# Two-layer decoder on one core: one block up to the wide attention, row scales of the quantised layer by halves

**Profile.** The page is one execution under the profiler, slowest core; times in us unless marked ns, Lnnn a source line. Parts: engine busy times, 40 slices in busy tenths (PEclk is TensorE's granted clock), DMA queues, the critical chain, the costliest instruction groups (busy, mean ns, idle before and its releaser), DMA issues. The chain is left out here.

```text
span 464.8 us, 10855 instructions
## 1 busy us (share of the span) xinstructions
PE 407.5 (88%) x4215; PEld 279.7 (60%) x4215; DVE 335.6 (72%) x731; ACT 296.5 (64%) x554; POOL 189.8 (41%) x155
## 2 busy tenths in 40 slices
PE   5999788988956677989998789999999999999992
PEld 2466325565633463768866535745668778888871
DVE  4488798667976985365718549978987787777786
ACT  1798686639956753777766358957885655665640
POOL 6662394445311801353613066157411115455411
PEclk9999999999986788999999989999999999999998
DMA  3741000000000000200000030000000242331101
GB/s 109 191 130 34 0 0 3 0 2 1 3 2 0 0 1 7 67 10 20 20 8 8 8 96 2 3 1 3 3 2 1 49 142 99 96 96 47 45 1 47
DMA packets 23374, 15.76 MB, mean 34 GB/s; under 512 B 9541, under 2 KB 22042, under 8 KB 23322
## 3 DMA queue, kind: packets, MB, share of 16 engines
q1 hardware_dynamic: 22488, 14.69, 10.9%
q10 hardware_dynamic: 834, 0.37, 0.3%
HBM read 14.49 MB, written 0.56 MB: 32 GB/s over the span
## 5 line engine op out<-in xcount | busy, mean ns | idle before, releaser
L382 POOL TENSOR_TENSOR Kx<-KT,head_of 128x1024 f32<-128x1024 f32 x32 | 60.4, 1897 | 38.8 <-PE psum L893 25.7
L757 DVE TENSOR_REDUCE mx<-psum 128x16 f32<-128x1024 f32 x32 | 39.1, 1223 | 21.8 <-PE psum L893 21.6
L2176 DVE TENSOR_TENSOR psum<-psum,sg 128x512 f32<-128x512 f32 x48 | 33.2, 698 | 21.3 <-PE psum L1566 11.9
L2140 ACT ACTIVATE sg<-psum 128x512 f32<-128x512 f32 x48 | 28.4, 597 | 21.6 <-PE psum L1566 21.2
L605 ACT ACTIVATE Pr<-Pr 128x512 f32<-128x512 f32 x64 | 36.8, 624 | 5.8 <-DVE Pr L766 4.3
L1564 PE MATMUL psum<-XH,WH 128*128 128x512 f32 x96 | 38.3, 399 | 0.2 <-DVE XL L852 0.2
L1565 PE MATMUL psum<-XL,WH 128*128 128x512 f32 x96 | 37.9, 395 | 0.0
L1566 PE MATMUL psum<-XH,WL 128*128 128x512 f32 x96 | 37.9, 395 | 0.0
L2146 ACT ACTIVATE PH<-psum 128x512 fp32r<-128x512 f32 x48 | 28.6, 596 | 11.9 <-DVE psum L2176 11.9
L619 ACT ACTIVATE PT<-psum 128x512 f32<-128x512 f32 x64 | 34.7, 596 | 1.8 <-PE psum L917 0.4
L917 PE MATMUL psum<-identf,Pr 128*128 128x128 f32 x256 | 34.0, 275 | 1.9 <-ACT Pr L605 1.2
(11 more groups left out here) (352 smaller groups left out, 1053.4 us busy)
## 6 DMA issues: line engine op xcount, KB each, us to landing
weight<-routing_rows SPq DMA_DIRECT2D x8, 512.0 KB, 4.5
We<-in_L_ffn_wg_dram SPq DMA_DIRECT2D x8, 192.0 KB, 2.4
We<-in_L_ffn_wu_dram SPq DMA_DIRECT2D x8, 192.0 KB, 2.5
We<-in_L_ffn_wd_dram SPq DMA_DIRECT2D x8, 192.0 KB, 3.9
QKr<-in_L_attn_w_qkv_dram SPq DMA_DIRECT2D x32, 32.0 KB, 1.9
ffw<-in_L_attn_ff_w_dram SPq DMA_DIRECT2D x2, 256.0 KB, 3.0
C<-in_ctx_dram SPq DMA_DIRECT2D x1, 512.0 KB, 4.5
bw<-in_L_ffn_w_dram SPq DMA_DIRECT2D x2, 256.0 KB, 3.7
```

The lines of the kernel that those rows point to most:

```text
L382: return pool.tensor_tensor(ch["Kx"][:, t % 2, :, :], ch["KT"][:, tile_cols(t)].unsqueeze(1).to_broadcast([P, 8, P]), ch["head_of"][:, :]. ...
L757: dve.tensor_reduce(mx[:, s, :], scores_of(s), AX, ALU.max).then_inc(max_done, 1)
L2176: dve.tensor_tensor(psum[:, HC + c, :], psum[:, HC + c, :], sg[:, c, :], ALU.mult).then_inc(prod_done, 1)
```

**Old kernel.**

| | us |
|---|---|
| median of 3 runs (lowest, highest) | 462.72 (462.27, 463.15) |
| the profiled execution's own time | 466.63 |
| its span | 464.8 |
| busy: TensorE / VectorE / ScalarE / GpSimd | 407.5 / 335.6 / 296.5 / 189.8 |
| granted TensorE clock, share of full speed | 0.966 |

**Task.**

```python
def act_quant(x):
    scale = 127.0 / jnp.clip(jnp.max(jnp.abs(x), axis=-1, keepdims=True), 1e-05)
    return jnp.clip(jnp.round(x * scale), -128, 127) / scale

x = _layernorm(x + _L0_xattn_ref(x, ctx_1024, ...))          # cross attention, 16 heads
h = depthwise_conv1d(bit_linear(x, w1).transpose(0, 2, 1), conv_w, conv_b).transpose(0, 2, 1)
x = _layernorm(x + bit_linear(jax.nn.silu(h), w2))           # bit_linear rounds its rows with act_quant
x = _layernorm(x + _L1_attn_ref(x, L1_attn_w_qkv, L1_attn_w_o))   # 16 wide heads of 64 per pair of sequences
```

**Modification.** The first three blocks become one; the clear of semaphores with the empty block now stands behind the wide attention, ahead of the last block. Semaphores of stages that are done are cleared by GpSimd amid the cross attention. The row scales of the quantised layer are found by halves, the first half's in the cross attention, ahead of the norm's last four tiles on VectorE. The statistics of the norm behind the quantised layer are taken between its last row sums. That norm's five products without a use behind all its transposes become three between its halves. The wide attention begins with the first half's projection and two value tiles.

```diff
+    def rows(self, dve, ch, half):          # class RowScale
+        tiles = slice(half * TH, (half + 1) * TH)
+        self.own(dve, dve.tensor_reduce(self.amax[:, 0, tiles], self.x[:, tiles, :], AX, ALU.max,
+                                        apply_absolute_value=True))
+        self.inverses(dve, 0, tiles)
+        self.steps(dve, ch, 0, tiles)
+    def clear(self, pool):                  # class Retired
+        self.nc.clear_and_free_semaphores(self.sems)
+        pool.memset(self.ch["clear_pad"][:, :], 0.0).then_inc(self.cleared, 1)
...
 # norm, tensor engine
-                    pe.wait_ge(stats_done, 1)
+                    if given is None:
+                        pe.wait_ge(stats_done, 1)
+                    else:
+                        half_ready(pe, after, 1)
...
-                for _n in range(fill):
+                    for _n in range(fill if half == 0 else 0):
...
 # attend, GpSimd and VectorE
+            if retired is not None:
+                pool.wait_ge(scores_done, 1)
+                pool.wait_ge(max_done, 1)
+                pool.wait_ge(exp_done, 1)
+                retired.clear(pool)
...
+            if between is not None:
+                dve.wait_ge(applied, TH)
+                between(dve)
             apply_last(dve)
...
 # quantized_ffn, VectorE
-            for half in range(2):
-                half_ready(dve, after, half)
-                own(dve.tensor_reduce(amax[:, 0, half * TH:(half + 1) * TH], x[:, half * TH:(half + 1) * TH, :], AX, ALU.max,
-                                      apply_absolute_value=True))
-            inverses(0, slice(0, NT))
-            steps(0, slice(0, NT))
-            dve.wait_ge(back_done, 1)
-            for half in range(2):
-                for t in range(half * TH, (half + 1) * TH):
-                    dve.wait_ge(x_rounded, t + 1)
-                    dve.tensor_scalar(xs[:, t, :], xs[:, t, :], -ROUND, back[:, 0, t:t + 1], ALU.add, ALU.mult)\
-                        .then_inc(x_scaled, 1)
-            low(0)
+            dve.wait_ge(retired.cleared, 1)
+            scale.rows(dve, ch, 1)
+            dve.wait_ge(back_done, 2)
+            for t in range(NT):
+                dve.wait_ge(x_rounded, t + 1)
+                dve.tensor_scalar(xs[:, t, :], xs[:, t, :], -ROUND, back[:, 0, t:t + 1], ALU.add, ALU.mult)\
+                    .then_inc(x_scaled, 1)
+                if t == TH + 1:
+                    low(0)
             low(1)
...
             add_tile(3)
-            for t in range(TH, NT):
-                add_tile(t)
-            dve.wait_ge(added, NT)
+            for t in range(TH):
+                statistics(t)
+            add_tile(4)
+            head.variance(dve, 0)
+            add_tile(5)
+            statistics(4)
+            statistics(5)
+            add_tile(6)
+            statistics(6)
+            add_tile(7)
+            statistics(7)
+            head.variance(dve, 1)
...
 # wide_attention, tensor engine
-            project_both(0)
+            pe.wait_ge(*split_ready)
+            project(0, 0, (0,))
             for t in range(2):
                 project_values(0, t)
+            project(0, 0, (1,))
+            project(0, 1)
             scores(0)
...
 # decoder
-        with joined_stages(nc, ch, clear=True):
-            rows = quantized_ffn(nc, ch, X, R)
-            norm(nc, ch, R, X, XH, after=rows, spare=0, low=XL, fill=5, table=ACT.Exp)
-
-        wide_attention(nc, ch, ins["L1_attn_w_qkv"], ins["L1_attn_w_o"], X)
-        wide.close()
+            rows, head, split_ready = quantized_ffn(nc, ch, X, R, scale, retired)
+            _, parts = norm(nc, ch, R, X, XH, after=rows, spare=0, low=XL, fill=3, table=ACT.Exp, head=head)
+            wide_attention(nc, ch, ins["L1_attn_w_qkv"], ins["L1_attn_w_o"], X, parts, split_ready)
+        wide.close()
...
-        with joined_stages(nc, ch):
+        with joined_stages(nc, ch, clear=True):
```

More of the change, by code:

```diff
@@ L236, in load_inputs, with __init__, statistics, variance @@
     return later, ((x_in0, 16), (x_in1, 16)), (copies, copies_ready)
+class NormHead:
+    def __init__(self, nc, ch, src, eps):
+        s = ch.norms % 2
+        ch.norms += 1
+        self.src, self.eps = src, eps
+        self.stats, self.mv, self.rstd, self.var = (ch[n][:, s] for n in ("nstats", "nmv", "nrstd", "nvar"))
+        self.stats_done, self.agg_done, self.var_done, self.root_done = stage_semaphores(
+            nc, ch, "stats_done", "agg_done", "var_done", "root_done")
+    def statistics(self, dve, t, ready):
+        dve.wait_ge(*ready)
+        dve.bn_stats(self.stats[:, t, :], self.src[:, t, :]).then_inc(self.stats_done, 1)
+    def variance(self, dve, half):
+        for t in range(half * TH, (half + 1) * TH):
+            dve.wait_ge(self.stats_done, t + 1)
+            dve.bn_aggr(self.mv[:, t, :], self.stats[:, t, :]).then_inc(self.agg_done, 1)
+        dve.wait_ge(self.agg_done, TH * (half + 1))
+        part = slice(half * TH, (half + 1) * TH)
+        dve.tensor_scalar(self.var[:, part], self.mv[:, part, 1], self.eps, None, ALU.add).then_inc(self.var_done, 1)
@@ new lines, with __init__, own, inverses @@
+class Retired:
+    def __init__(self, nc, ch, sems):
+        self.nc, self.ch, self.sems = nc, ch, list(sems)
+        (self.cleared,) = stage_semaphores(nc, ch, "cleared")
+    def clear(self, pool):
+        self.nc.clear_and_free_semaphores(self.sems)
+        pool.memset(self.ch["clear_pad"][:, :], 0.0).then_inc(self.cleared, 1)
+        self.ch.current = [a for a in self.ch.current if not any(a is b for b in self.sems)]
+class RowScale:
+    def __init__(self, nc, ch, x):
+        self.x, self.count = x, 0
+        self.amax, self.inv, self.back = ch["amax"], ch["inv"], ch["back"]
+        self.chain, self.scale_done, self.back_done = stage_semaphores(nc, ch, "chain", "scale_done", "back_done")
+    def own(self, dve, ins):
+        ins.then_inc(self.chain, 1)
+        self.count += 1
+        dve.wait_ge(self.chain, self.count)
+    def inverses(self, dve, m, tiles):
+        amax, inv = self.amax[:, m, tiles], self.inv[:, m, tiles]
+        self.own(dve, dve.tensor_scalar(amax, amax, 1e-5, None, ALU.max))
+        self.own(dve, dve.reciprocal(inv, amax))
+        dve.tensor_scalar(inv, inv, 127.0, None, ALU.mult).then_inc(self.scale_done, 1)
+    def steps(self, dve, ch, m, tiles):
+        dve.tensor_scalar(self.back[:, m, tiles], self.amax[:, m, tiles], ch["wmean"][:, m:m + 1], 1.0 / 127.0, ALU.mult,
+                          ALU.mult).then_inc(self.back_done, 1)
+    def rows(self, dve, ch, half):
[4 more added lines that the diff above has]
+        self.steps(dve, ch, 0, tiles)
@@ L240, in norm @@
 def norm(nc, ch, src, dst, featT=None, gain=None, shift=None, eps=1e-5, out=None, after=None, spare=None, low=None,
-         sums=None, ahead=False, turn_halves=(0, 1), project=None, behind=None, fill=0, table=None):
+         sums=None, ahead=False, turn_halves=(0, 1), project=None, behind=None, fill=0, table=None, head=None):
     psum, par = ch["psum"], ch["params"]
     with ExitStack() as st:
-        s = ch.norms % 2
-        ch.norms += 1
-        stats, mv, rstd, var = (ch[n][:, s] for n in ("nstats", "nmv", "nrstd", "nvar"))
@@ L254, in norm @@
-        stats_done, agg_done, var_done, root_done, normed = stage_semaphores(
-            nc, ch, "stats_done", "agg_done", "var_done", "root_done", "normed")
+        given = head
+        if head is None:
+            head = NormHead(nc, ch, src, eps)
+        stats, mv, rstd, var = head.stats, head.mv, head.rstd, head.var
+        stats_done, agg_done, var_done, root_done = head.stats_done, head.agg_done, head.var_done, head.root_done
+        (normed,) = stage_semaphores(nc, ch, "normed")
@@ L298, in _ @@
                 total(0)
-            statistics(0)
+            if given is None:
+                statistics(0)
             if ahead:
@@ L307, in _ @@
             else:
-                statistics(1)
+                if given is None:
+                    statistics(1)
                 if not ahead:
@@ L342, in _ @@
                     mm.then_inc(turned, 1)
-                for _n in range(fill):
-                    pe.matmul(psum[:, spare, :], ch["identb"][:, :],
-                              ch["causal"][:, :].unsqueeze(1).to_broadcast([P, 8, S]), start=True, stop=True)
+                    for _n in range(fill if half == 0 else 0):
+                        pe.matmul(psum[:, spare, :], ch["identb"][:, :],
+                                  ch["causal"][:, :].unsqueeze(1).to_broadcast([P, 8, S]), start=True, stop=True)
                 if behind is not None:
@@ L376, in _ @@
                 sp.wait_ge(stored, 32)
+    if low is not None:
+        return (normed, TH, 0), (low_kept, 1, 0)
     return (normed, TH, 0), (feat_kept, 1, 0) if project is None else (proj_kept, 1, 0)
@@ L481, in attend @@
```

(69 more changed lines are left out.)

2 lines of the change are left out of this document (1 added, 1 removed).

**Outcome.** Run time went down by 0.73%.

The changed kernel takes 460.77 us (median of 15 runs, 458.48 to 463.90); the kernel before, run in turn with it, takes 463.74 us (462.16 to 467.29). The ratio is 0.9927, 95% interval 0.9901 to 0.9953: about 3.4 us faster. Two further timings of the same changed kernel gave 0.9964 (0.9934 to 0.9994) and 0.9912 (0.9880 to 0.9944), so 2 to 4 us.

A forecast was written before the change was run, and what follows sets the result against it. No engine was taken as saturated: one chain through VectorE, ScalarE and TensorE counts in full. The forecast wrote 462.72 - 3.7 - 3.3 + 1.3 = 457.4 us, with 8 chances in 10 between 455.2 and 460.6 us.

The forecast's parts named there:

- The entry into the quantised layer: From cross attention's end into the quantised layer: gap removed, reduction moved ahead, rounding partly hidden; about 3.7 us won.
- the meeting and the early table load: Before the quantised layer's first reduction: the 1.83 us gap where VectorE meets the others goes; ScalarE's table load becomes idle-time work.
- the halves: Row scales by halves: 0.69 us of reduction moved ahead, about 1.6 us of rounding hidden, less 0.4 us of delay.
- The norm: Norm behind the quantised layer: statistics between row sums let applying start 1.8 us earlier.
- From the norm to the first projection: Fewer products without a use and no block's end before the first projection; 1.5 us net won.
- The block's end moved behind the wide attention: Behind the wide attention: clear and empty block lengthen the 0.51 us gap to one like 1.83 us; costs 1.3 us.
- The way to slower: TensorE enters the wide attention at the lower clock for its first 14 us; adds about 7 us, 464 us; slower: 0.07.
- The step that failed: Wide attention after its start: the sum held no term for a change in its length.

The follow-up runs named there:

- a kernel that differs from before only behind that stretch: The kernel before with the fourth pair's probabilities normalised ahead of the split needing the late load, on GpSimd: 465.33 us, 1.0016 of before.

**Why the prediction was right and where it was not.**

**Main cause of the measured gain.** The kernel is faster because one chain that nothing overlaps, from the cross attention's last tiles to the wide attention's first projection, got shorter: from the root of the cross attention's norm to that projection it took 46.57 us in two traces of before, in which TensorE had the lower clock for part of the last row sums, and 44.55 us in a third, of a kernel that differs from before only behind that stretch, where the clock there was full. In the changed kernel it took 38.77 us with the lower clock there and 37.03 and 37.51 us with the full one. At like clock that is 7.0 to 7.8 us less, and 7.0 us were forecast. The kernel is faster by only 2 to 4 us (ratios 0.9912 to 0.9964 in three timings); in the traces the wide attention behind the chain takes 82.9 to 86.1 us in place of 81.0 us, and the block's end behind that 1.97 us in place of 0.51 us.

**The entry into the quantised layer, 3.7 us forecast.** It measured 3.7 to 4.2 us (12.02 us down to 7.81, 8.33 and 8.34 us). The parts were not as forecast: with the meeting of engines taken away but the row scales found for all eight tiles at once, the entry took 10.95 us, so the meeting and the early table load bring 1.07 us and not 1.83 us, and the halves bring 2.6 to 3.1 us and not 1.9 us. The gap itself did shrink from 1.83 to 0.23 us in that kernel; some 0.5 us of it are lost again behind it, for from the first rounding to the first tap sum it takes 7.42 us in place of 6.95 us. There the first half's low part now stands ahead of the last two tiles' scaling on VectorE, so that TensorE turns those two later; that this is the whole loss was not tested.

**The norm, 1.8 us forecast for its statistics.** From the first row sum to the first applied tile it measured 2.0 us with the lower clock in the row sums on both sides (6.71 us in place of 8.74 us) and 1.9 us with the full clock on both sides (5.49 us in place of 7.41 us). The 3.25 us between 8.74 and 5.49 us hold 1.3 us of clock.

**From the norm to the first projection, 1.5 us forecast.** It measured 2.09 us (5.32 us down to 3.23 us) against the two traces of before in which the five products without a use took 2.34 us, and 1.41 us against the one in which they took 1.24 us at the full clock (4.64 us down to 3.23 us). The three new ones ran at the full clock: 0.81 us for all three, where 0.47 us apiece were forecast. With the wide attention put back into a block of its own this stretch took 4.63 us.

**The block's end moved behind the wide attention, 1.3 us of cost forecast.** It measured 1.46 us. What hangs on it was not forecast: TensorE is idle there for 2.87 us in place of 1.40 us, and in two of the changed kernel's three traces the last block then begins at a granted clock of 0.79; in the third it stays at 1.00, and the last block takes 197.4 us and not 198.4 to 199.1 us. The kernel before shows both cases too, 0.79 with 199.05 us and 1.00 with 197.14 us.

**The way to slower.** The forecast's rival, the lower clock in the wide attention's first 14 us, did not come: from its first projection at 174.9 us to 195 us of the changed kernel's first trace the clock is granted at 1.00. With the wide attention put back into a block of its own it came in part: the stage began at 177.1 us, the clock was 0.69 from 176 to 180 us and 0.89 from 180 to 184 us, and the first scores' maximum came 1.6 us later.

**The step that failed.** The forecast time lay inside the range, but one step of it missed. The sum took the wide attention as unchanged once it had begun, so that all that was won ahead of it would arrive at its end. In the traces the stage lengthened by 1.9 to 5.1 us, 3.9 us on the mean of three; that term was put at nothing. Of the first trace's 5.1 us, 0.7 us are its new first order, and most of the rest belongs to one late load: SyncE took 3.12 us to issue four transfers that took 1.86 us before, GpSimd stood waiting for them ahead of probabilities that were ready, TensorE sat idle for 2.03 us, and the clock fell to 0.79 for the 8 us around it. In the trace with 1.9 us the wait was 0.3 us, and 0.9 us are traced to nothing. With the fourth pair's normalising put ahead of the split that needs the late load on GpSimd, the load stalled nearly as much (2.73 and 3.00 us) and the stage took 81.50 and 81.59 us: that shows the way from the stall to the stage's length. A code load of 16 KB beside each stalled issue points to what stalls it; no run moved one alone. The exchange does not account for the whole of the missing time. Timed beside the changed kernel at 461.05 us, that order took 460.87 us. In its two traces the last block began at 0.62 and 0.66 of the clock and took 200.1 and 200.5 us, where the changed kernel's took 197.4 to 199.1 us; and the changed kernel's three traces are of the slowest execution of two timings and of the fastest of the third, so how long the stage is in a usual one is not known. Why the clock is lower at the last block there stays open: a short stage ahead of it does not decide it, as with the row scales of all tiles found at once the stage took 81.12 us and the last block began at 0.81.

**The arithmetic.** 462.72 - 3.7 - 3.3 + 1.3 is 457.0 us, not the 457.4 us that the forecast wrote and used. By the measured ratio 462.72 us would become 459.3 us, 1.9 us above the forecast; the median of the timed runs, 460.77 us, stands against 463.74 us of before. The gains came out about as forecast, and a loss of several microseconds that the forecast did not see fitted into its range: that much of the right number is luck. The stretches of the three traces, against the first two of before, come to 3.86 + 2.84 + 2.09 us won, 3.92 + 1.46 us lost, 3.4 us net, as timed. That they agree to the tenth is chance as well, since against the trace of before with the full clock 2.0 us less are won.

**What to carry to other kernels.**

What is won on a chain ahead of a stage arrives behind it only if that stage waits for nothing else; its late loads, and what their consumer does while it waits for them, belong in the sum. An engine that serves two purposes in order should not wait for a transfer ahead of work that is ready and that the bottleneck needs. Where a meeting of all engines is moved, look at the clock of what follows it. Take more than one trace before a microsecond is credited to a stretch, compare stretches at the same clock, and see whether the traced execution was a usual one of its kernel.

**What the runs showed of the hardware.**

The same four transfers on one queue took 1.85 to 1.86 us to issue in four traces and 2.67 to 3.23 us in seven, each of the seven with two packets of code, 16 KB apiece, in the same few microseconds. Over all eleven traces, from 15 us on, all 45 issues of SyncE that took over 0.8 us, before and after the change, start within 0.6 us of the start of such a code load. The kernel that finds the row scales of all eight tiles at once, whose entry into the quantised layer was some 3 us slower, had no stall at the four transfers, with the same program on SyncE: what counts is whether the two fall together.

TensorE's clock behind a wait of like length was not the same in each execution: after 2.87 us of idle time at the end of the merged block the last block's first 8 us were granted 1.00 in one trace of the changed kernel and 0.79 in two. The four first products of that block took 1.96 us at the full clock (2.4 GHz) and 3.75 us at the lower level (1.2 GHz), in both traces of the kernel that normalises ahead of the split. The Trainium skill's page "TensorE: Matmul & The Clock Gate", part 1, says that the lower clock is what TensorE falls back to without activity and that activity brings the other back; both directions are seen here.
